# Smaller first transfers for a gated cross-attention kernel, and no TensorE products ahead of them

### What is the reference?

```
# per batch element: x (128, 512), ctx (128, 512); H, DH = 32, 128; all float32
h   = rmsnorm(layernorm(x)) * ln_weight
q   = h @ w_q.T;  k = ctx @ w_k.T;  v = ctx @ w_v.T          # 512 -> 32 heads of 128
s   = q k^T per head + position_bias, masked;  p = softmax(s), 0 where masked
x1  = x + tanh(g_xattn) * (layernorm(x) + (p v) @ w_out.T)
z   = layernorm(x1)
out = x1 + tanh(g_ffn) * (z @ W.T + bias + sum over n of 2 * lora_weights[n] * (z @ A_n.T) @ B_n.T)
```

### What was edited?

The context's tokens come in two halves, and the first block in four transfers of one chunk each; a half of the tokens goes ahead of chunk 0 and the other ahead of chunk 1. TensorE waits for each chunk by itself, and for each half of the tokens. The second block comes in two halves. The six products at the beginning are left out. ScalarE waits for both halves of the tokens before it splits them, as it did for the whole.

```diff
-WARM_UP = 6
+WARM_UP = 0
...
 def landed(n):
-    return 16 * (n // STAGES + (n % STAGES != 0))
+    return 16 * (n // STAGES + (n % STAGES > 1))
...
-        first_in = [sem(f"first_in{h}") for h in range(2)]
+        first_in = [sem(f"first_in{c}") for c in range(NC)]
+        second_in = [sem(f"second_in{h}") for h in range(2)]
+        cx_half_in = [sem(f"cx_half_in{i}") for i in range(2)]
...
             if n == 0:
-                engine.wait_ge(first_in[c // 2], 16)
+                engine.wait_ge(first_in[c], 16)
+            elif n == 1:
+                engine.wait_ge(second_in[c // 2], 16)
...
-            sp.dma_start(cx_t[:, :, :], ctx_t).then_inc(cx_in, 16)
...
                 if n == 0:
+                    for c in range(NC):
+                        if c < 2:
+                            own = slice(2 * c, 2 * c + 2)
+                            sp.dma_start(cx_t[:, own, :], ctx_t[:, own, :]).then_inc(cx_half_in[c], 16)
+                        sp.dma_start(stage[:, 0, c, :], source[:, c, :]).then_inc(first_in[c], 16)
+                    sp.dma_start(x_tok[:, :], x).then_inc(x_in, 16)
+                elif n == 1:
                     for h in range(2):
                         own = slice(2 * h, 2 * h + 2)
-                        sp.dma_start(stage[:, 0, own, :], source[:, own, :]).then_inc(first_in[h], 16)
-                    sp.dma_start(x_tok[:, :], x).then_inc(x_in, 16)
+                        sp.dma_start(stage[:, 1, own, :], source[:, own, :]).then_inc(second_in[h], 16)
...
                     wait_block(pe, n, c)
+                    if n == 0 and c % 2 == 0:
+                        pe.wait_ge(cx_half_in[c // 2], 16)
...
-            pe.wait_ge(cx_in, 16)
...
-            act.wait_ge(cx_in, 16)
+            act.wait_ge(cx_half_in[0], 16)
+            act.wait_ge(cx_half_in[1], 16)
```

More of the change, by code:

```diff
@@ L128, in gated_block @@
         ps_last, ps_f = (ps_k, ps_v), (ps_s, ps_turn)
-        x_in, cx_in, mask_in, rows_in, ffn_bias_in, lora_in = (
-            sem(n) for n in ("x_in", "cx_in", "mask_in", "rows_in", "ffn_bias_in", "lora_in"))
-        first_in = [sem(f"first_in{h}") for h in range(2)]
+        x_in, mask_in, rows_in, ffn_bias_in, lora_in = (
+            sem(n) for n in ("x_in", "mask_in", "rows_in", "ffn_bias_in", "lora_in"))
+        first_in = [sem(f"first_in{c}") for c in range(NC)]
+        second_in = [sem(f"second_in{h}") for h in range(2)]
+        cx_half_in = [sem(f"cx_half_in{i}") for i in range(2)]
         stage_in = [sem(f"stage_in{i}") for i in range(STAGES)]
```

### What does the profiler show before the change?

The page is one execution under the profiler, slowest core; times in us unless marked ns, Lnnn a source line. Parts: engine busy times, 40 slices in busy tenths (PEclk is TensorE's granted clock), DMA queues, the critical chain, the costliest instruction groups (busy, mean ns, idle before and its releaser), DMA issues.

```text
span 140.4 us, 2102 instructions; the slowest of 8 cores (138.7 to 140.4 us)
## 1 busy us (share of the span) xinstructions
PE 130.1 (93%) x760; PEld 112.8 (80%) x760; DVE 102.6 (73%) x106; ACT 96.4 (69%) x157; POOL 23.8 (17%) x25
## 2 busy tenths in 40 slices
PE   5349999999999899989999999999999999999991
PEld 5249999976787688868888888888888888889891
DVE  0105115379989886999999779967996798999552
ACT  3200122479969969999888988898889699991300
POOL 2002003011021000300030003000830087700320
PEclk9999999999999999999999999999999999999999
DMA  5999999999999999999999999999999995000002
GB/s 121 163 405 363 320 317 338 353 341 325 328 372 346 334 323 361 348 331 346 348 333 304 308 326 301 317 358 354 315 348 350 339 310 124 0 0 5 0 0 75
DMA packets 7223, 38.42 MB, mean 274 GB/s; under 512 B 937, under 2 KB 1198, under 8 KB 3118
## 3 DMA queue, kind: packets, MB, share of 16 engines
q1 hardware_dynamic: 7200, 38.29, 82.9%
q10 hardware_dynamic: 14, 0.00, 0.0%
HBM read 38.03 MB, written 0.26 MB: 273 GB/s over the span
## 4 chain that ended last, share of the span: by engine, by line
PE 72%; DVE 9%; ACT 6%; DMA 6%; issue 5%; SPq 0%; ACTq 0%
DVE w_lo L695 6%; DMA stage<-weights_dram 6%; PE ps_pv L411 5%; PE ps_k L295 4%; PE ps_out L372 4%; ACT w_hi L540 4%; PE ps_k L322 3%; PE ps_v L317 3%; PE ps_q L317 3%; PE ps_v L318 3%; PE ps_q L318 3%; PE ps_out L367 3%; PE ps_v L322 3%; PE ps_q L322 3%; PE ps_out L369 3%
## 5 line engine op out<-in xcount | busy, mean ns | idle before, releaser
L695 DVE TENSOR_TENSOR w_lo<-stage,w_hi 128x2048 fp32r<-128x2048 f32 (+1 forms) x33 | 68.1, 2085 | 11.3 <-ACT w_hi L540 11.3
L540 ACT CAST w_hi<-stage 128x2048 fp32r<-128x2048 f32 (+1 forms) x33 | 55.3, 1710 | 0.0
L254 POOL TENSOR_TENSOR bias_mask<-bias_stage,mask_add 128x512 f32<-128x512 f32 x8 | 10.3, 1290 | 84.4 <-DVE scores L703 71.3
L589 ACT ACTIVATE prob<-scores,neg_max 128x128 f32<-128x128 f32 x32 | 12.5, 394 | 2.5 <-DVE neg_max L706 2.5
L317 PE MATMUL ps_v<-w_hi,cx_hi_t 128*128 128x512 f32 x32 | 13.3, 417 | 0.0
L318 PE MATMUL ps_v<-w_hi,cx_lo_t 128*128 128x512 f32 x32 | 12.6, 393 | 0.0
L367 PE MATMUL ps_out<-w_hi,at_hi_t 128*128 128x512 f32 x28 | 11.3, 403 | 0.0
L369 PE MATMUL ps_out<-w_hi,at_lo_t 128*128 128x512 f32 x28 | 10.9, 390 | 0.0
L295 PE MATMUL ps_k<-cx_t,stage 128*128 128x128 f32 x32 | 6.3, 385 | 4.4 <-DMA stage<-weights_dram 4.4
L317 PE MATMUL ps_k<-w_hi,cx_hi_t 128*128 128x512 f32 x24 | 9.9, 414 | 0.2 <-ACT w_hi L540 0.2
L317 PE MATMUL ps_q<-w_hi,xn_hi_t 128*128 128x512 f32 x24 | 9.9, 414 | 0.0
(11 more groups left out here) (148 smaller groups left out, 240.6 us busy)
## 6 DMA issues: line engine op xcount, KB each, us to landing
stage<-weights_dram SPq DMA_DIRECT2D x31, 1024.0 KB, 19.3
bias_stage<-bias_dram SPq DMA_DIRECT2D x8, 256.0 KB, 18.6
stage<-weights_dram SPq DMA_DIRECT2D x2, 512.0 KB, 8.1
stage<-w_t_dram SPq DMA_DIRECT2D x1, 1024.0 KB, 21.7
cx_t<-ctx_t_dram SPq DMA_DIRECT2D x1, 256.0 KB, 3.2
x_tok<-x_dram SPq DMA_DIRECT2D x1, 256.0 KB, 8.8
lora_b_sb<-lora_bt_dram SPq DMA_DIRECT2D x1, 256.0 KB, 14.7
lora_a_t<-lora_a_dram SPq DMA_DIRECT2D x1, 256.0 KB, 16.9
```

The source lines that it names most:

```text
L540: a.copy(w_hi[:, m % RING, own, :], stage[:, n % STAGES, own, :]).then_inc(part_hi, 1)
L589: last = a.activation(prob[:, j, :], scores[:, j, :], ACT.Exp, bias=neg_max[:, j:j + 1], scale=1.0, accum_out=row_sum[:, j:j + 1])
L695: v.tensor_tensor(w_lo[:, m % RING, own, :], stage[:, n % STAGES, own, :], as_f32(w_hi[:, m % RING, own, :]), ALU.subtract).then_inc(part_ ...
```

### What were the times without the change?

| | |
|---|---|
| median of 3 runs | 142.21 us (141.94 to 142.61) |
| the profiled execution's own time | 142.19 us |
| its span, the slowest of 8 cores | 140.4 us (cores 138.7 to 140.4) |
| busy: TensorE matmul, weight load | 130.1 us (93%), 112.8 us (80%) |
| busy: VectorE, ScalarE, GpSimd | 102.6 us (73%), 96.4 us (69%), 23.8 us (17%) |
| read from HBM | 38.03 MB, 273 GB/s over the span |
| chain that ended last | PE 72%, DVE 9%, ACT 6%, DMA 6%, issue 5% |

### What did the forecast say?

TensorE, waiting for the first half of the first block, was taken as the bound. 142.2 - 2.8 (earlier k0) + 0.6 (waits for blocks) = 140.0 us, put at 140.2 us for unevenness between cores, range 139.0 to 142.1.

### Faster or slower?

The kernel now needs 0.67% more time.

The changed kernel takes 143.43 us (142.61 to 143.89, 10 runs) and the kernel before 142.38 us (141.88 to 143.0, 10 runs): a ratio of 1.0067, 95% interval 1.0051 to 1.0083. It is slower by 1.0 us.

What follows compares the result with a forecast made beforehand.

Steps and rivals of the forecast that it cites:

- What bounds the start: At the first block, TensorE waits 4.38 us, starts k0 at 9.03 us, and everything else waits for it up to q0.
- The gain at k0: First block's products: 384 KB ahead instead of 768 KB, 4 us gained at best, 2.8 us kept at k0's end.
- The stream: Weight blocks from v0 on: no earlier, v0 lands near 23.5 us; 0.6 us of the gain lost to waits.
- The shift reaches the end: Behind the stream's first blocks, TensorE, VectorE and ScalarE keep their order, so the earlier start carries to the kernel's end.
- The products left out: Six products at the beginning, ending at 4.65 us: leaving them out costs nothing, as k0 runs slowly anyway.
- The other side: At the start, more and smaller transfers delay x, and v0 and k2 by 2 us: 142.8 us; slower, chance 0.07.
- The third part of it: In k0, gaps between chunks keep TensorE slow for longer; part of the slower case of 142.8 us.

### Why was the prediction wrong?

**The main cause.** The changed kernel is slower by 1.0 us (143.43 against 142.38 us) because its stream of weights ran about 0.3 MB behind from the first 8 us on (0.85 MB for 1.17 MB by then), and the kernel has next to no slack for that. The first block that ScalarE and VectorE split, v0, landed in the mean of the cores at 24.1 us before, 0.2 us ahead of its first cast; in the changed kernel it landed at 25.6 us and was cast at 25.7 us and not at 24.3 us. Two runs carry this. When 512 KB of other data were loaded ahead of v0 in the kernel before, with all work in front unchanged, it took 145.48 us against 144.02 us. When the changed kernel got its early transfers out of closed areas in DRAM, with the same number of transfers and the same packet sizes, it had moved 1.30 MB by 8 us instead of 0.72, cast v0 1.7 us earlier, and took 143.92 us instead of 145.39 us on the same chip, where the kernel before took 143.60 us.

So what made the stream late lies for the most part in where the new transfers read: each takes 2 KB out of every 8 KB row (1 KB of 2 KB for the context, 4 KB of 8 KB for the second block), while the DMA engines are in a slow phase of long packets. With only the first block moved to a tensor of its own, rows and transfers unchanged, more bytes came by 8 us (1.05 MB), yet it took 145.67 us: its place alone does not make the loss. Open are which of the three splits costs how much, how much is the place of the second block, and whether the four transfers more cost something besides.

**What bounds the start.** The prediction took TensorE's wait for the first half block as the bound and all that follows as hanging on k0, the products of the first block. That is how the chain of the kernel before reads, but the step failed: it named the engine that was last by a hair. With closed areas q0, the products of the third block, started at 17.3 us in the mean, where the prediction wanted it, and the kernel took 143.92 us against 143.60 us for the kernel before: no gain, since ScalarE then stood waiting for v0 (3.60 us on core 0).

**The gain at k0.** It was put at 4 us at best and 2.8 us kept at the end of k0. Measured: k0 starts 0.3 us earlier (8.44 for 8.75 us), ends 0.25 us earlier, and q0 starts 0.2 us earlier (19.03 for 19.25 us). This is the term of the sum that was mis-sized most. It went by the kilobytes ahead of k0 (384 for 768), as if they came at a steady rate. The trace of the kernel before shows how unsteady it is: on core 0, 182 GB/s between 2 and 4 us, 76 GB/s between 4 and 6 us, 209 GB/s up to 8 us. The first chunk falls into that phase, and in the four microseconds from 3 us a core of the changed kernel moved 0.42 MB in the mean, one of the kernel before 0.57 MB.

**The stream.** The prediction said that it doesn't come earlier, which held, and its sum gave 0.6 us of the gain to waits for blocks. The sum had no term for a stream that comes later. v0 was taken 1.4 us later, and the waits of ScalarE for blocks went from 0 to 3.9 us a core to 4.1 to 10.2 us. This term decided the sign: it took the 0.2 us gained at q0 and 1.05 us more.

**The rest of the way.** "The shift reaches the end" was right as a mechanism, and for the wrong shift: the lateness of the stream reached the end, and its last block landed 1.8 us later (120.4 for 118.6 us). The page of the kernel before held a hint: a median of 19.3 us from issue to landing for whole blocks with a ring of eight, and on core 3 a first cast of v0 only 0.8 us behind its landing. The rates of the two kernels are alike behind the third slice, mostly 300 to 360 GB/s, so that bytes lost early were not made up (0.32 MB behind at 8 us, 0.30 MB at 23 us). The Trainium skill, DMA: Bandwidth & Descriptors, Where 436 GB/s comes from, gives about 358 GB/s as the share of HBM's rate that a core has when both cores of a pair stream. The slices of the trace agree.

**The products left out.** The six products of `ident` were said to cost nothing when they go. That held: with them back the changed kernel took 145.25 us against 145.39 us, 0.1 us apart. Behind the 4.4 us of idle time that followed them in the kernel before, k0 ran at a slow pace all the same, 195 ns an instruction against 120 ns in q0 (core 3), and without them it takes 5.3 to 6.7 us for 5.2 to 6.3 us before.

**The other side.** The strongest way to a slower kernel was named: more and smaller transfers delay x and the blocks v0 and k2 by 2 us, with 142.8 us. In the main that is what happened (x was read at 11.5 us for 10.6, v0 1.4 us late), and a slower kernel got a chance of 0.07. The third part of it, gaps between chunks that keep TensorE slow for longer, did not come: k0 runs in one piece on all eight cores of the changed kernel. The way was priced mainly as the loss of a gain, and it was a loss by itself.

### What carries over to other kernels?

Where a kernel is fed by a stream that never pauses, read how long the consumer's data had been there before it was used, at several points behind the start, before an earlier start is given any worth: here the slack was under 1 us, and bytes decided and not the first product. Cutting the first transfer to start sooner cost rate where each piece took a part of every row; if it must be cut, try the pieces laid out in DRAM as closed areas. The layout may be worth more without the cut: the kernel before, with its own transfers from such areas, took 151.89 us for 152.86 us on a chip with a lower clock, and was not measured at full clock. The rate of the first microseconds is read from narrow windows of the trace, never from the mean.

### What did the runs show of the hardware that was not expected?

From about 3 to 7 us the DMA engines of the kernel before and of the changed one move few packets, and each takes long: the 4 KB ones of the kernel before 430 ns in the mean of all cores, most of them 159 ns behind 8 us. The 2 KB packets read out of 8 KB rows took 278 ns in the changed kernel and 360 ns in its second profile, the same packets from closed areas 150 ns, and 84 ns is what most take later. Why the phase exists, and why the stride makes it deeper, no run here shows. The Trainium skill, DMA: Bandwidth & Descriptors, Latency and other measured facts, tells of copies that run slower when the rows in HBM lie a large power of two apart, and advises padding or closed tiles. It measured steps of 512 KB to 8 MB; here the step is 8 KB, and closed areas helped as well.

Open too is why, with closed areas, the cores moved only 4.72 MB between 8 and 23 us (6.02 less 1.30) where the changed kernel on the same chip moved 5.05 MB (5.77 less 0.72). It keeps part of the early gain from lasting.

TensorE's slow pace at the start is not always seen in the granted clock. On core 0 of the kernel before it read 0.50 between 10 and 12 us, the lower of the two levels (1.2 GHz), with 11 matmuls in 2 us; on core 3 it read 1.00 there, with 12. The number of matmuls tells the pace, and both cores had stood idle for some 4 us ahead of it.
